# An adaLN transformer pair: tail normalisation on ScalarE, constant products, and a reordered middle

**Profile.** How to read it: one execution, slowest core, us unless ns; L and a number is a source line. 1 busy time by engine, 2 the same in 40 slices (tenths; PEclk the granted TensorE clock), 3 DMA queues, 4 the chain that set the end, 5 groups by cost and what they waited for, 6 DMA issues and landing times.

```text
span 983.9 us, 22324 instructions
## 1 busy us (share of the span) xinstructions
PE 895.1 (91%) x7816; PEld 388.9 (40%) x7816; DVE 826.3 (84%) x1132; ACT 672.2 (68%) x1303; POOL 464.8 (47%) x620
## 2 busy tenths in 40 slices
PE   8799999999999999998999999998896999998866
PEld 7333222232232232322322322322333777775655
DVE  6679799999999999999999999998553565756883
ACT  1232699898898898998988988988582444553312
POOL 3333688381220274653732575148657603145562
PEclk9899799999999999999999999999798899998988
DMA  8256000006101101101011122130003135444221
GB/s 198 66 112 123 20 10 7 9 8 195 33 7 34 33 7 33 33 9 31 7 36 31 36 64 62 36 71 7 6 2 91 65 94 161 133 127 143 76 74 55
DMA packets 93329, 57.74 MB, mean 59 GB/s; under 512 B 51479, under 2 KB 88183, under 8 KB 93239
## 3 DMA queue, kind: packets, MB, share of 16 engines
q1 hardware_dynamic: 81798, 43.06, 17.3%
q0 software_dynamic: 7552, 11.35, 3.7%
q10 hardware_dynamic: 3888, 2.06, 1.0%
HBM read 28.64 MB, written 22.54 MB: 52 GB/s over the span
## 4 chain that ended last, share of the span: by engine, by line
PE 55%; ACT 16%; issue 11%; DVE 9%; POOL 5%; DMA 2%; ACTq 1%; SPq 0%; POOLq 0%; DVEq 0%
PE ps L759 17%; ACT prob L1236 16%; PE ps L702 9%; PE ps L728 8%; PE ps L951 4%; PE ps L611 3%; PE ps L975 2%; PE ps L873 2%; POOL x_slots L2388 2%; PE ps L894 1%; PE ps L622 1%; DVE x L1800 1%; DVE bn_st L1370 1%; PE ps L796 1%; DVE xh L1390 1%
## 5 line engine op out<-in xcount | busy, mean ns | idle before, releaser
L1488 DVE TENSOR_REDUCE mxp<-ps 128x2 f32<-128x1024 f32 x512 | 597.9, 1216 | 24.9 <-PE ps L702 23.9
L1236 ACT ACTIVATE prob<-ps 128x512 f32<-128x512 f32 x1024 | 552.8, 595 | 76.0 <-PE ps L728 41.2
L759 PE MATMUL ps<-prob,vp 128*32 128x256 f32 x4096 | 330.3, 395 | 26.2 <-ACT prob L1236 10.9
L702 PE MATMUL ps<-kst,qst 48*128 48x512 f16 x1024 | 200.9, 389 | 2.8 <-DMA qst<-nmp 1.3
L728 PE MATMUL ps<-qst,kst 50*128 50x512 f16 x1024 | 199.6, 382 | 3.9 <-ACT prob L1236 3.9
L759 PEld LDWEIGHTS ps<-prob,vp 128*32 128x32 f32 x4096 | 81.4, 108 | 191.4 <-ACT prob L1236 104.9
L702 PEld LDWEIGHTS ps<-kst,qst 48*128 48x128 f16 x1024 | 49.1, 93 | 226.0 <-issue 171.4
L728 PEld LDWEIGHTS ps<-qst,kst 50*128 50x128 f16 x1024 | 88.8, 94 | 47.0 <-ACT prob L1236 17.3
L2142 POOL TENSOR_TENSOR att_u<-o_x,rec 128x256 f32<-128x256 f32 x16 | 9.9, 621 | 146.5 <-DVE rec L1512 146.4
L2119 POOL DMA_DIRECT2D qst<-nmp x120 | 62.3, 527 | 4.5 <-POOL nmp L2091 4.5
L2088 POOL TENSOR_SCALAR nms<-nmT 128x32 f32<-128x32 f32 x16 | 4.6, 290 | 113.0 <-DVE nmT L1499 102.8
(11 more groups left out here) (327 smaller groups left out, 1182.3 us busy)
## 6 DMA issues: line engine op xcount, KB each, us to landing
xg<-x_slots SPq DMA_DIRECT2D x46, 128.0 KB, 2.2
y_slots<-ysb SPq DMA_DIRECT2D x46, 128.0 KB
x_slots<-zero SPq DMA_DIRECT2D x10, 512.0 KB, 3.9
att_t<-att_u SPq DMA_DIRECT2D x256, 8.0 KB
qst<-q_parts SPq DMA_DIRECT2D x90, 32.0 KB, 1.9
gu_raw<-gu_stage POOLq DMA_DIRECT2D x4, 704.0 KB, 3.6
kst<-k_parts SPq DMA_DIRECT2D x18, 128.0 KB, 5.3
qst<-nmp SPq DMA_DIRECT2D x130, 0.5 KB
```

The costliest lines, as they stand in the source:

```text
L702: last = nc.tensor.matmul(ps[:, 2 * p + b, :], qst[rows, g, a, P * j:P * (j + 1)], kst[rows, GP * g + a, CH * m:CH * (m + 1)], start=True, ...
L759: last = nc.tensor.matmul(ps[VW * k:VW * (k + 1), 7, own], vp[:, g, t, k, :], prob[:, t % 2, k, own], start=t == 0 and half == 0, stop=t = ...
L1236: nc.scalar.activation(prob[:, t % 2, k, :], ps[:, banks[(G * t + k) % len(banks)], :], ACT.Exp, scale=exp_scale).then_inc(p_s, 1)
L1488: nc.vector.tensor_reduce(own, ps[:, 2 * p:2 * p + 2, :], AX.X, ALU.max).then_inc(mx_read, 1)
```

**Timings so far.**

| | us |
|---|---|
| median of 3 runs | 984.47 (982.92 to 988.91) |
| the profiled execution | 985.74 |
| its span | 983.9 |
| PE, DVE, ACT, POOL busy | 895.1, 826.3, 672.2, 464.8 |
| granted TensorE clock, mean | 0.966 |
| PE busy, and clock, 740 to 760 us | 12.69 of 20, 0.93 |
| PE busy, and clock, 945 to 965 us | 15.25 of 20, 0.83 |

**Computes.**

```python
def _layernorm(x, axis, eps=1e-5):
    m, v = jnp.mean(x, axis, keepdims=True), jnp.var(x, axis, keepdims=True)
    return (x - m) / jnp.sqrt(v + eps)
# layer 0; x is [2048, 256]; sa, ca, ga, sb, cb, gb come from c and wmod
h = _layernorm(x) * (1 + ca) + sa
x = x + ga * _L0_attn_ref(h, ...)      # 16 heads of 16, softmax over all 2048 tokens
h = _layernorm(x) * (1 + cb) + sb
x = x + gb * _L0_ffn_ref(h, ...)       # router, top 2 of 8 experts, and a shared expert
# layer 1
h = _layernorm(x) * (1 + ca) + sa
x = x + ga * _L1_attn_ref(h, ...)      # att (256x256) = relu scores of the first 32 tokens; h @ att
h = _layernorm(x) * (1 + cb) + sb
x = x + gb * _L1_ffn_ref(h, ...)       # binarised 256x256 weight, and a bias
```

**Change tried.**

- Layer 1 normalises on ScalarE: `x * rs + shift` with `shift = -mean * rs`, where `shift` is made by two more small operations of GpSimd for each deviation; `mv1` and `rs1` become two buffers.
- Between the last products of layer 1 stand constant products (`keep_running`, 38 in all), whose results nothing reads.
- Beside the last unit the turns, the router logits and the sort come some steps earlier; in the shared expert the work on chunk 3 comes one step later.
- GpSimd: both subtractions of the expert down weights (`down_low`) move behind chunk 3's attention output, the multiplications by row behind both `input_rest`, and the attention output of the last unit is gated after 14 scatters and added after all 24 of part 0, where it was gated before the first and added after 10.
- SyncE stores the last maxima before it moves the attention output of unit 13; at the start the order of a projection and of one `residue` changes.

```diff
@@ -65,7 +65,7 @@
 EARLY_V = 3
-FILL = [("i", 5), ("i", 6), ("v", 3), ("i", 7), ("v", 4), ("i", 8), ("v", 5), ("i", 9),
+FILL = [("v", 3), ("i", 5), ("i", 6), ("i", 7), ("v", 4), ("i", 8), ("v", 5), ("i", 9),
@@ -113,7 +113,8 @@
         mv0, rs0 = new("mv0", [P, NT, 2]), new("rs0", [P, NT])
-        mv1, rs1 = new("mv1", [P, TPC, 2]), new("rs1", [P, TPC])
+        mv1, rs1 = new("mv1", [P, 2, TPC, 2]), new("rs1", [P, 2, TPC])
+        shift1, shifte = new("shift1", [P, 2, TPC]), new("shifte", [P, TPC])
@@ -519,9 +520,9 @@
                     load_down(ffw_in[2])
-            move_attention(NU - 3)
...
             store_max(NG - 1)
+            move_attention(NU - 3)
@@ -659,10 +660,10 @@
-            def keep_running(n):
+            def keep_running(n, bank=6, src=ones):
                 for _ in range(n):
-                    nc.tensor.matmul(ps[:, 6, 0:P], ones[:], ones[:], start=True, stop=True)
+                    nc.tensor.matmul(ps[:, bank, 0:P], src[:], src[:], start=True, stop=True)
@@ -839,21 +840,18 @@
                     turn1(0, 0)
+                    turn1(0, 1)
             def beside_last(t):
-                if t == 0:
-                    turn1(0, 1)
+                if t in (0, 1):
+                    turn1(1, t)
                 if t in (2, 3):
-                    turn1(1, t - 2)
-                if t == 4:
-                    logits(0, 2, 0)
-                if t in (5, 6):
-                    turn1(2, t - 5)
-                if t == 7:
-                    logits(1, 2, 32)
-                if t == 9:
+                    turn1(2, t - 2)
+                if t in (3, 4):
+                    logits(t - 3, 2, 32 * (t - 3))
+                if t == 6:
                     logits(2, 2, 64)
-                if t == 14:
+                if t == 12:
@@ -906,11 +904,11 @@
             def beside_shared(n):
-                if n in (4, 5):
-                    if n == 5:
+                if n in (5, 6):
+                    if n == 6:
                         pe.wait_ge(h_full_s, KT * (NC - 1) + 1)
-                    turn(ln(1, NC - 1), n - 4, 5, tokens_of_chunk(NC - 1))
-                if n == 7:
+                    turn(ln(1, NC - 1), n - 5, 5, tokens_of_chunk(NC - 1))
+                if n == 8:
@@ -1117,15 +1115,19 @@
             l1_feed(0)
+            keep_running(7, 2, ident)
...
             pe.wait_ge(f_s, 2)
+            keep_running(6, 2, ident)
...
             pe.wait_ge(za_s, 6)
+            keep_running(4, 2, ident)
...
             pe.wait_ge(hdt_s, TS)
+            keep_running(13, 2, ident)
@@ -1133,8 +1135,10 @@
             l1_feed(2)
-            for h in range(2):
-                end_turn(1, h)
+            keep_running(5, 1, ident)
+            end_turn(1, 0)
+            keep_running(3, 1, ident)
+            end_turn(1, 1)
@@ -1248,7 +1252,7 @@
             unit(NU - 2, False, 1)
-            unit(NU - 1, False, 0, exps={11: 0}, banks=(4, 5, 6, 3))
+            unit(NU - 1, False, 0, exps={8: 0}, banks=(4, 5, 6, 3))
@@ -1262,12 +1266,12 @@
                 nc.scalar.activation(hid_hi[0:rows, n % 2, :], hid[0:rows, n % 2, :], ACT.Copy).then_inc(hid_hi_s, 1)
-                if n in (4, 5):
-                    ft = n - 4
+                if n in (5, 6):
+                    ft = n - 5
...
                                          bias=mcol[0][:, 6 + ft:7 + ft]).then_inc(h_hi_s, 1)
-                if n == 7:
+                if n == 8:
@@ -1306,6 +1310,23 @@
                                          bias=mcol[1][:, col + ft:col + 1 + ft]).then_inc(hc_s, 1)
+            def normalise(n, d):
+                q = ln(n, d)
+                act.wait_ge(rs_s, 2 * (q + 1))
+                act.wait_ge(tr_ps, KT * q)
+                for j in range(TPC):
+                    nc.scalar.activation(xhs[d % 2][:, j, :], x[:, TPC * d + j, :], ACT.Identity, scale=rs1[:, q % 2, j:j + 1],
+                                         bias=shift1[:, q % 2, j:j + 1]).then_inc(xh_s, 1)
+            def end_normalise(m, h):
+                act.wait_ge(e_rs, 2 * (2 * m + h + 1))
+                if m:
+                    act.wait_ge(e_tr, h + 1)
+                for j in (2 * h, 2 * h + 1):
+                    nc.scalar.activation(xhe[:, j, :], x[:, END + j, :], ACT.Identity, scale=rse[:, j:j + 1],
+                                         bias=shifte[:, j:j + 1]).then_inc(e_xh, 1)
@@ -1326,8 +1347,14 @@
                     leave_tile(i - 2)
+                if i == 38:
+                    normalise(2, 0)
...
                     l1_modulate(2, 0)
+                if i == 43:
+                    normalise(2, 1)
+                if i == 46:
+                    normalise(3, 0)
@@ -1337,13 +1364,20 @@
+            normalise(2, 2)
             l1_modulate(3, 0)
+            normalise(3, 1)
...
             l1_modulate(3, 1)
+            for h in range(2):
+                end_normalise(0, h)
+            normalise(3, 2)
...
             for h in range(2):
+                end_normalise(1, h)
+            for h in range(2):
@@ -1363,30 +1397,28 @@
                 q = ln(n, c)
-                mv = mv0[:, TPC * c:TPC * (c + 1), :] if n < 2 else mv1[:]
+                mv = mv0[:, TPC * c:TPC * (c + 1), :] if n < 2 else mv1[:, q % 2]
...
                 if n > 1:
-                    dve.wait_ge(xh_s, TPC * q)
+                    dve.wait_ge(xh_s, TPC * (q - 1))
...
                 dve.wait_ge(rs_s, 2 * (max(q, ln(1, NC - 2)) + 1 if n == 1 else q + 1))
-                if n > 1:
-                    dve.wait_ge(tr_ps, KT * q)
-                elif n == 1:
+                if n == 1:
...
                     t = TPC * c + j
-                    mean, rs = (mv0[:, t, 0:1], rs0[:, t:t + 1]) if n < 2 else (mv1[:, j, 0:1], rs1[:, j:j + 1])
-                    dst = xh[:, q % 2, j, :] if n == 0 else (tokens_of_chunk(c) if n == 1 else xhs[c % 2])[:, j, :]
+                    mean, rs = mv0[:, t, 0:1], rs0[:, t:t + 1]
+                    dst = xh[:, q % 2, j, :] if n == 0 else tokens_of_chunk(c)[:, j, :]
@@ -1480,6 +1512,7 @@
             modulate(3)
+            residue(3)
@@ -1532,8 +1565,8 @@
                     reduce_pair(i, p, 2 * s + p)
-                if s < EASY - 3:
-                    residue(3 + s)
+                    if s == 0 and p == 0:
+                        residue(EASY - 1)
@@ -1670,9 +1703,10 @@
             unit(NU - 2, False, 1, beside=beside_last_but_one)
-            for c in range(NC - 1):
-                normalise(1, c)
+            normalise(1, 0)
+            normalise(1, 1)
             both_halves(0)
+            normalise(1, 2)
@@ -1700,16 +1734,16 @@
             def beside_shared(n):
-                if n == 2:
+                if n == 3:
...
                     statistics(1, NC - 1)
-                if n == 3:
+                if n == 4:
                     normalise(1, NC - 1)
-                if n in (4, 5):
-                    halves(NC - 1, n - 4, 5)
-                if n == 7:
+                if n in (5, 6):
+                    halves(NC - 1, n - 5, 5)
+                if n == 8:
                     router_logits(1, 5)
-                if n == 8:
+                if n == 9:
@@ -1905,7 +1939,6 @@
                     gathered(1, (0,))
-                    normalise(2, 0)
@@ -1921,13 +1954,11 @@
                     gathered(2, (0,))
-                    normalise(2, 1)
...
                     gathered(2, (2,))
-                    normalise(3, 0)
@@ -1956,15 +1987,6 @@
-            def end_normalise(m, h):
-                i = 2 * m + h
-                dve.wait_ge(e_rs, 2 * (i + 1))
-                if m:
-                    dve.wait_ge(e_tr, h + 1)
-                for j in (2 * h, 2 * h + 1):
-                    nc.vector.tensor_scalar(xhe[:, j, :], x[:, END + j, :], mve[:, j, 0:1], rse[:, j:j + 1],
-                                            ALU.subtract, ALU.mult).then_inc(e_xh, 1)
@@ -1972,10 +1994,8 @@
-            normalise(2, 2)
...
             feed(0)
-            normalise(3, 1)
@@ -1983,15 +2003,10 @@
             feed(1)
-            end_normalise(0, 0)
-            end_normalise(0, 1)
-            normalise(3, 2)
...
             feed(2)
-            for h in range(2):
-                end_normalise(1, h)
@@ -2022,11 +2037,18 @@
                 cols = slice(TPC * c, TPC * c + width) if n < 2 else slice(0, TPC)
-                mv, rs = (mv0, rs0) if n < 2 else (mv1, rs1)
+                mv, rs = (mv0, rs0) if n < 2 else (mv1[:, q % 2], rs1[:, q % 2])
...
                 nc.gpsimd.tensor_scalar(veps[:, 0:width], mv[:, cols, 1], EPS, None, ALU.add).then_inc(rs_s, chunks)
+                if n >= 2:
+                    nc.gpsimd.tensor_scalar(shift1[:, q % 2], mv[:, cols, 0], -1.0, None, ALU.mult)
                 pool.wait_ge(rs_s, 2 * q + chunks)
-                nc.gpsimd.tensor_tensor(rs[:, cols], veps[:, 0:width], m05[:, 0:width], ALU.pow).then_inc(rs_s, chunks)
```

(33 more changed lines are left out.)

**Outcome.** The edit cost 0.77% of the run time.

| | before | changed |
|---|---|---|
| median, us (12 runs each) | 983.75 (980.91 to 988.91) | 991.54 (988.46 to 996.52) |
| ratio of the changed kernel to before | | 1.0077, 95% interval 1.0061 to 1.0093 |
| profiled execution, us, and its span | 985.74, 983.9 | 989.49, 987.1 |
| from the start to the first exponential of unit 0 | 106.9 | 95.3 |
| from there to the first exponential of unit 14 | 542.8 | 541.8 |

The kernel became slower by 0.77%. The stretches of the two traces show gains of 11.6 us at the start and 4.9 us in unit 14, losses of 3.9 us in unit 15, 7.6 us in the shared expert and 9.9 us in the tail, and small gains of 1.0 and 0.7 us elsewhere; they add up to the 3.2 us between the two spans. The tail is the last stretch of the table.

The account below looks back on a forecast made before the run. The prediction saw no single bound: TensorE and ScalarE in the last unit, waits over GpSimd in the shared expert, short steps of all engines in the tail. Sum: 984.5 - 1.5 - 3 = 980 us, range 974 to 986.

Parts of the forecast that it names:

- The step that failed: Tail: gains from earlier normalisations, clock and VectorE room, less longer deviations and ScalarE waits, save about 3 us net.
- the last normalisations start earlier on ScalarE: Tail: the last four normalisations take 2.33 us behind other VectorE work; starting earlier on ScalarE is worth 1.5 us.
- a higher clock: Tail: with the clock kept up, the last group of 16 products gives 1.2 us, the others perhaps 1 us.
- room on VectorE: Tail: VectorE gains another 1 us of room.
- 0.5 us in each deviation: Tail: each deviation gets 0.5 us longer, on the path perhaps three times.
- ScalarE waiting between expert tiles: Charged against the tail's gains: ScalarE waits between expert tiles, 0 to 1 us.
- The step with a mis-sized term: Shared expert: the two moved subtractions of 4.5 us can hold VectorE there, charged at 3 us.
- the stretch from unit 14 to the first expert tile: Of 4 us saved ahead, the middle being 1 us worse, some 1 to 2 us remain at the first expert tile.
- moving the first subtraction: Ahead of the last unit: GpSimd's 4.54 us subtraction holds up VectorE's three normalisations; moving it saves 4 us.
- The scatters: Router and sort come earlier, so scattering starts about 10 us sooner, near 729.
- chunk 3's deviation: After all 24 scatters, gate and addition, at about 762: 1 to 2 us later, with one more 4 us shared step before.
- The strongest way to the other side: Sort no earlier, chunk 3's deviation 8 us later, subtractions hold the shared expert fully: about 990 us; no separate chance.

**Why the prediction was wrong.**

The prediction said 980 us, slightly faster; the kernel took 991.54 us against 983.75.

**The main cause of the measured outcome is the normalisation on ScalarE.** With it put back on VectorE, and everything else changed, the kernel took 979.56 us: it costs 12 us. The new order at the start, alone on the kernel before, saves 11 us (973.21; 7 to 15 by the interval). The other parts together are what is left, the difference of the ratios 0.9956 and 0.9888: they cost 0.68%, about 7 us, and are as uncertain as the 11. No run takes these 7 us apart in full.

**The step that failed: the tail, from the 36th expert tile to the end.** The prediction took 1.5 us as gain because the last normalisations start earlier on ScalarE, 1.2 and 1 us for a higher clock and 1 us for room on VectorE, charged 0.5 us in each deviation, on the path three times, and 0 to 1 us for ScalarE waiting between expert tiles, and came to a saving of 3 us. The tail grew by 9.9 us in the traces. What the runs tell apart:
- The two small GpSimd operations added to each deviation (a deviation is GpSimd's computation of the scale for one normalisation) cost 4.7 us. With VectorE normalising and only these two kept, the ratio to the kernel before rose from 0.9956 to 1.0004. The prediction priced them at 0.5 us and three places; each deviation got 0.8 us longer, at ten places, and GpSimd's list also issues the gathers that the next statistics wait for.
- The order of ScalarE's list costs 4.3 us. With two modulations put ahead of the normalisations that they don't need, the ratio fell from 1.0077 to 1.0033. The prediction had no term for it. A normalisation that waits 7.6 us for its deviation held up a modulation whose input was ready 8.6 us earlier; TensorE then stood 10.17 us and ran its next 16 products in 6.51 us instead of 3.7.
- ScalarE, which every expert tile needs, stood 5.97 us for a deviation. With the first two normalisations put one expert tile later, where VectorE had them, the median fell by about 2 us (987.7 to 985.3 us), but the intervals overlap and the tail of the trace stayed as long (104.6 against 104.7 us). So no price is shown for this wait.
- What is left of the 12 us, about 3 us if the first two add up, was not isolated. The longer operation would fit a part of it: four in 2.07 us on ScalarE instead of 1.39 on VectorE.

The Trainium skill says, in "Perfetto Trace Analysis", section "Optimizing Scalar/DVE Operations", that moving some work to ScalarE may make sense where VectorE is saturated. Here VectorE was busy 13.13 of 20 us at 925 to 945 before the change, so that condition was not met; no run here shows the move where it is.

**The step with a mis-sized term: the subtractions in the shared expert.** The prediction saw the stretch from unit 14 to the first expert tile 1.5 us shorter; in the traces it is 6.6 us longer. That moving the first subtraction saves 4 us ahead of the last unit was right (unit 14 fell from 43.2 to 38.3 us). That both cost 3 us in the shared expert was too little: with them left out, and also with them put back in their old places, the shared expert was 6.6 to 6.7 us shorter. VectorE's subtraction of two SBUF operands, 0.68 us alone, took 4.72 and 3.59 us beside them. But with them put back the time did not move (991.87 us): unit 14 was 5.4 us longer again, and the second one held up the earlier ranks by 4.2 us. So their new place is not what the 7 us come from; the new order of the work around them remains, and no run isolates it. The Trainium skill has the rule in "SBUF — State Buffer", section "Who interferes with whom": a VectorE instruction with two SBUF inputs and a GpSimd instruction that reads SBUF exclude each other for a whole instruction, and a `tensor_reduce` on trn2 does not take part. The trace agrees on the two inputs: 5.14 us instead of 0.96 for the addition beside the subtraction. A reduction beside a multiplication kept its 0.18 us, but it read PSUM; no run shows one that reads SBUF there.

**The step that was missing: the start.** The prediction gave it no term. One value projection moved ahead in the filling work and one residue moved ahead of the maxima saved 11 us, while everything else in the change lost about 19. Before, TensorE had stood still for 2.99 and 2.07 us for a residue behind two maxima in VectorE's list, and the granted clock was 0.70 over 45 to 60 us; with the new order alone it was 1.00. Without this gain, which nobody had counted on, the miss would have been larger.

**What held.** The scatters came 11 us earlier apart from the start (about 10 were forecast), and chunk 3's deviation came 2.6 us later apart from the start (9.0 us earlier in the traces, 11.6 of them from the start; 1 to 2 later were forecast). The last 16 products took 3.72 instead of 4.94 us, as forecast, and 3.62 us with VectorE normalising. But the tail of that kernel, which has the constant products, was only 1.0 us shorter than before (99.1 against 100.1 us), where 2.2 us had been put down for the clock. The strongest way to the other side was given with 990 us, near what was measured, by a sort that comes no earlier and by subtractions that hold the shared expert up in full. The second came true for the most part; the sort did come earlier, and the normalisation on ScalarE was not in it, so the number is near by luck.

**What to carry to other kernels.**

Moving an operation to an engine with free time moves it into that engine's list: ask what stands behind it there while it waits, and put work whose input is ready ahead of it. Where a small operation is added, count every place in which its engine's list lies on the path; two operations of 0.2 us at ten places cost 4.7 us here, where the same engine issued the gathers. A long GpSimd operation on SBUF had a price in both places where VectorE read two SBUF operands on the path; beside work that read PSUM it had none. And a bundle of edits should be priced hunk by hunk, the inconspicuous ones at the start too.

**What the runs showed of the hardware.**

- A GpSimd operation on 128x4 elements is 0.2 us long in its row, but two of them put the next indirect DMA off by 0.8 us (2.44 us after the start of the deviation against 1.65). A longer pause ahead of the DMA (0.61 us against 0.28) and the pauses between the operations are the rest.
- A VectorE operation on two SBUF operands that meets a long GpSimd subtraction takes several times as long: 4.72 us against 0.68, and 5.14 us against 0.96. A long GpSimd multiplication holds it too: 2.54 us in the kernel without the subtractions. An operation that reads PSUM and SBUF kept 0.74 us inside a subtraction.
- ScalarE takes 0.52 us for each of four 128x256 operations from SBUF (four in 2.07 us), VectorE 0.35 (four in 1.39 us, in the kernel with the normalisation put back on it).
- TensorE's last 16 products took 3.62 to 3.72 us behind constant products, and 4.94 and 4.85 us in two kernels without them. Where the wait was 10.17 us long, with no constant products in it, the granted clock was 0.66 over the 20 us from 925 to 945, and the next 16 products took 6.51 us.
